# Loading a tile's rows apart from its expert's weights, with more weight places in the last batch and a sum by blocks

### What is the reference?

```python
# a selective scan (Mamba), once forward and once over the reversed rows, D_INNER 256, D_STATE 16
xn = layernorm(x) * gamma + beta
x1 = layernorm(2 * x + mamba_f(xn) + mamba_b(xn[:, ::-1])[:, ::-1])
# 8 experts; each row uses its best two, weighted by a softmax over these two
top_vals, top_idx = top_k(x1 @ Wg + bg, 2)
w = softmax(top_vals)
h = x1 @ W0[e] + b0[e]                # 128 -> 512
g = silu(x1 @ W1[e] + b1[e])          # 128 -> 512
y = (h * g) @ W2[e] + b2[e]           # 512 -> 128
out = layernorm(x1 + sum of w * y over the two chosen experts)
```

### What was edited?

The load of a tile's rows becomes an event of its own (`xs_load`), listed ahead of the tile's weights, with its own semaphore; the transposes wait for it, and the product `g` waits for the weights. In the last batch W0 and W1 rotate through nine places: the four of before and the five buffers in which the scan held its rows. The 16 gathers are ordered by block of rows with a semaphore for each block, and the sum of the outputs is eight events, one for each block, at steps 44 to 58 instead of one at step 58. Behind the scan ScalarE reloads its table for exponentials only ahead of what uses it.

```diff
-OUT_COMBINE = 58
+COMBINE = {44 + 2 * i: i for i in range(BLK)}
...
+            ffn_at(start_of(u - 2) + 3 + j if u > 1 else start_of(-1) - 1 + 2 * u + j, "xs_load", 2 * u + j)
             ffn_at(start_of(u - 1) - 1 + j, "tile_load", 2 * u + j)
...
+def tile_weights():
+    used, places = {}, []
+    for q in range(B):
+        for i in range(TILES):
+            at = len(places)
+            nth = i % (ROWS + W_RING)
+            if q < B - 1:
+                place = at % W_RING
+            elif nth < ROWS:
+                place = W_RING + nth
+            else:
+                place = nth - ROWS
+            uses = used.setdefault(place, [])
+            places.append((place, len(uses), uses[-1] if uses else None))
+            uses.append(at)
+    return places
...
+            def xs_load(q, i):
+                at = tile_index(q, i)
+                slot = at % RING
+                if i == 0:
+                    sp.wait_ge(scattered, 16 * 2 * BLK * (q + 1))
+                if at >= RING:
+                    q0, i0 = divmod(at - RING, TILES)
+                    sp.wait_ge(scratch_ready, TILE_AT["fold", q0, i0 // 2 - 1] + 1)
+                sp.dma_start(xs[:, slot, :], x_sorted[q % 2][i * P:(i + 1) * P, :]).then_inc(xs_loaded[slot], 16)
...
             def tile_load(q, i):
...
                 if at >= RING:
                     down_left(sp, *divmod(at - RING, TILES))
-                if at >= W_RING:
-                    sp.wait_ge(scratch_ready, TILE_AT["h", *divmod(at - W_RING, TILES)] + 1)
+                if prior is not None:
+                    sp.wait_ge(scratch_ready, TILE_AT["h", *divmod(prior, TILES)] + 1)
+                elif place >= W_RING:
+                    sp.wait_ge(product_ready, B * STEPS)
...
-                            pe.wait_ge(tile_loaded[at % RING], 16 * TILE_DMAS * (at // RING + 1))
+                            pe.wait_ge(xs_loaded[at % RING], 16 * (at // RING + 1))
...
+                    if name == "g":
+                        place, nth_use, _ = W_PLACES[at]
+                        pe.wait_ge(w_loaded[place], 16 * W_DMAS * (nth_use + 1))
...
                     elif name == "root":
+                        if b >= B:
+                            exp_ln_tables()
                         root(b, *arg)
...
-                        if follower[0] != "zsilu":
+                        if follower[0] != "zsilu" and b < B:
                             exp_ln_tables()
...
-            def combine(q):
-                dve.wait_ge(gathered, 16 * 2 * BLK * (q + 1))
...
+            def combine(q, i):
+                dve.wait_ge(gathered[i], 16 * 2 * (q + 1))
+                link(dve.scalar_tensor_tensor(x1[:, q % 2, i, :], y_back[:, i, :], weight1[:, q % 2, i:i + 1],
+                                              x1[:, q % 2, i, :], ALU.mult, ALU.add))
+                ins = dve.scalar_tensor_tensor(x1[:, q % 2, i, :], y_back[:, BLK + i, :], weight2[:, q % 2, i:i + 1],
+                                               x1[:, q % 2, i, :], ALU.mult, ALU.add)
```

More of the change, by code:

```diff
@@ L33 @@
 RING = 6
-TILE_DMAS = 5
+W_DMAS = 4
 ROWS3 = 3 * HB
@@ L182, in slot_events @@
         events.append((ROUTE[k][0], -1, ROUTE[k][1]))
-    if k == OUT_COMBINE:
-        events.append(("combine", -2))
+    if k in COMBINE:
+        events.append(("combine", -2, COMBINE[k]))
     events += [e for e in NORMS.get(k, []) if e[0] != "root"]
@@ L189, in slot_events @@
         events.append(("scatter", -1, SCATTER[k]))
-    return events + ffn_slot(k, "tile_load") + ffn_slot(k, "y_store")
+    return events + ffn_slot(k, "xs_load") + ffn_slot(k, "tile_load") + ffn_slot(k, "y_store")
 ITERATION = [e for k in range(STEPS) for e in slot_events(k)]
@@ L269, in tile_before @@
     return (q, i - 2) if i > 1 else (q - 1, TILES - 1 - i)
+def tile_weights():
[14 more added lines that the diff above has]
+    return places
+W_PLACES = tile_weights()
 def tiles_in(u):
@@ L417, in build @@
             sem(n) for n in ("x1_ready", "gap_ready", "ratio_ready", "comb_ready"))
-        chosen_ready, slots_ready, scattered, gathered, combined = (
-            sem(n) for n in ("chosen_ready", "slots_ready", "scattered", "gathered", "combined"))
-        tile_loaded = [sem(f"tile_loaded_{i}") for i in range(RING)]
+        chosen_ready, slots_ready, scattered, combined = (
+            sem(n) for n in ("chosen_ready", "slots_ready", "scattered", "combined"))
+        gathered = [sem(f"gathered_{i}") for i in range(BLK)]
+        xs_loaded = [sem(f"xs_loaded_{i}") for i in range(RING)]
+        w_loaded = [sem(f"w_loaded_{i}") for i in range(W_RING + ROWS)]
         y_stored = [sem(f"y_stored_{i}") for i in range(2)]
@@ L489, in tile_index, with w_of @@
             return q * TILES + i
+        def w_of(at, name):
+            place = W_PLACES[at][0]
+            if place < W_RING:
+                return (w1 if name == "g" else w0)[:, place, :]
+            return rows_bc[:, place - W_RING, 0 if name == "g" else 1, :]
         def row(q, k):
@@ L514, in _ @@
                              y_back[:, 0:1, :].to_broadcast([P, TILES, D])).then_inc(zeroed, 16)
-            def tile_load(q, i):
+            def xs_load(q, i):
                 at = tile_index(q, i)
@@ L520, in tile_load @@
                     sp.wait_ge(scattered, 16 * 2 * BLK * (q + 1))
+                if at >= RING:
+                    q0, i0 = divmod(at - RING, TILES)
+                    sp.wait_ge(scratch_ready, TILE_AT["fold", q0, i0 // 2 - 1] + 1)
+                sp.dma_start(xs[:, slot, :], x_sorted[q % 2][i * P:(i + 1) * P, :]).then_inc(xs_loaded[slot], 16)
+            def tile_load(q, i):
+                at = tile_index(q, i)
+                slot = at % RING
+                place, nth, prior = W_PLACES[at]
+                done = w_loaded[place]
+                if i == 0:
                     sp.wait_ge(slots_ready, q + 1)
@@ L525, in tile_load @@
                     down_left(sp, *divmod(at - RING, TILES))
-                if at >= W_RING:
-                    sp.wait_ge(scratch_ready, TILE_AT["h", *divmod(at - W_RING, TILES)] + 1)
+                if prior is not None:
+                    sp.wait_ge(scratch_ready, TILE_AT["h", *divmod(prior, TILES)] + 1)
+                elif place >= W_RING:
+                    sp.wait_ge(product_ready, B * STEPS)
                 e = sp.value_load(expert[0:1, q % 2, i:i + 1], min_val=0, max_val=E - 1)
[L529 to L533, removed]
+                sp.dma_start(w_of(at, "g"), a["W1"][bass.ds(e, 1), :, :].rearrange("o d h -> d (o h)")).then_inc(done, 16)
+                sp.dma_start(bias[:, slot, :], bias_rows[bass.ds(e, 1), :, :].rearrange("o r c -> r (o c)")).then_inc(done, 16)
+                sp.dma_start(w_of(at, "h"), a["W0"][bass.ds(e, 1), :, :].rearrange("o d h -> d (o h)")).then_inc(done, 16)
+                sp.dma_start(w2[:, slot], a["W2"][bass.ds(e, 1), :, :].rearrange("o (j p) d -> p (o j) d", p=P)).then_inc(done, 16)
             def y_store(q, u):
@@ L538, in y_store @@
                 if u == 0 and q > 1:
-                    sp.wait_ge(gathered, 16 * 2 * BLK * (q - 1))
+                    sp.wait_ge(combined, q - 1)
                 down_left(sp, q, 2 * u)
@@ L568, in _ @@
                         sp.dma_start(out_rows[q], x1[:, q % 2]).then_inc(stored, 16)
+                    elif name == "xs_load":
+                        xs_load(q, *arg)
                     elif name == "tile_load":
@@ L718, in scratch_tile @@
                             at = tile_index(q, t)
-                            pe.wait_ge(tile_loaded[at % RING], 16 * TILE_DMAS * (at // RING + 1))
+                            pe.wait_ge(xs_loaded[at % RING], 16 * (at // RING + 1))
                             mm = pe.transpose(bank[:, (2 + t % 2) * P:(3 + t % 2) * P], xs[:, at % RING, :], ident[:])
                 elif name in ("g", "h"):
-                    slot = tile_index(q, s) % RING
+                    at = tile_index(q, s)
+                    slot = at % RING
+                    w, part = w_of(at, name), 0 if name == "g" else 1
+                    if name == "g":
+                        place, nth_use, _ = W_PLACES[at]
+                        pe.wait_ge(w_loaded[place], 16 * W_DMAS * (nth_use + 1))
                     bank_wait(pe, TILE_AT["fold", q, s // 2 - 1])
                     claim()
-                    w, part = (w1, 0) if name == "g" else (w0, 1)
                     pe.matmul(bank, bias[:, slot, part * P:(part + 1) * P], which[:], start=True, stop=False,
@@ L728, in scratch_tile @@
                     for j in range(HB):
-                        mm = pe.matmul(bank[:, j * P:(j + 1) * P], w[:, tile_index(q, s) % W_RING, j * P:(j + 1) * P],
+                        mm = pe.matmul(bank[:, j * P:(j + 1) * P], w[:, j * P:(j + 1) * P],
                                        xsT[:, s // 2 % 2, s % 2, :], start=False, stop=(j == HB - 1),
@@ L1036, in gather @@
```

(15 more changed lines are left out.)

### What did one profiled run look like?

How to read it: one execution, slowest core, us unless ns; L and a number is a source line. 1 busy time by engine, 2 the same in 40 slices (tenths; PEclk the granted TensorE clock), 3 DMA queues, 4 the chain that set the end, 5 groups by cost and what they waited for, 6 DMA issues and landing times. The chain is left out here.

```text
span 2743.8 us, 43340 instructions
## 1 busy us (share of the span) xinstructions
PE 2314.7 (84%) x13802; PEld 1684.4 (61%) x13802; DVE 2023.9 (74%) x2869; ACT 1958.7 (71%) x3540; POOL 1931.5 (70%) x1135
## 2 busy tenths in 40 slices
PE   4878677998989899888999899889989889878773
PEld 2555445766666666656666666666667666666563
DVE  3899986788778887688777887788877897783121
ACT  4878666787777777778777777778777777764442
POOL 2999688766877687865978678876879669782202
PEclk8999888999999999989999899999999999998986
DMA  4444335655565555655566555565556555655552
GB/s 137 159 149 164 111 126 180 204 187 172 187 200 188 171 194 194 191 181 172 185 200 196 180 175 185 188 207 175 173 185 209 170 179 180 208 182 154 163 148 68
DMA packets 325651, 478.54 MB, mean 174 GB/s; under 512 B 32024, under 2 KB 207408, under 8 KB 325424
## 3 DMA queue, kind: packets, MB, share of 16 engines
q1 hardware_dynamic: 317232, 458.97, 52.0%
q0 software_dynamic: 8192, 16.79, 1.9%
HBM read 445.82 MB, written 29.83 MB: 173 GB/s over the span
## 5 line engine op out<-in xcount | busy, mean ns | idle before, releaser
L1006 POOL TENSOR_TENSOR state<-state,rows_bc 128x1024 f32<-128x1024 f32 x512 | 1207.7, 2360 | 359.4 <-DVE last L1173 231.1
L600 PE MATMUL y_acc<-ident,state 128*128 128x128 f32 x4096 | 568.5, 285 | 79.4 <-POOL state L1006 79.3
L600 PEld LDWEIGHTS y_acc<-ident,state 128*128 128x128 f32 x4096 | 505.6, 148 | 205.1 <-POOL state L1006 115.2
L1165 DVE TENSOR_TENSOR_SCAN state<-decay,last,drive 128x512 f32<-128x512 f32 x400 | 497.7, 1272 | 71.5 <-DVE drive L1142 32.4
L1165 DVE TENSOR_TENSOR_SCAN state<-decay,drive 128x512 f32<-128x512 f32 x400 | 475.0, 1213 | 37.9 <-ACT decay L778 26.3
L729 PE MATMUL scratch<-xsT,w 128*128 128x128 f32 x2944 | 474.4, 310 | 0.0
L729 PEld LDWEIGHTS scratch<-xsT,w 128*128 128x128 f32 x2944 | 399.0, 210 | 102.1 <-issue 102.1
L995 POOL TENSOR_TENSOR drive<-dtu,rows_bc 128x512 f32<-128x512 f32 x288 | 367.6, 1276 | 94.3 <-DMA rows_bc<-bc_rows 72.7
L766 ACT ACTIVATE decay<-dt,a_neg 128x512 f32<-128x512 f32 x512 | 364.6, 713 | 5.5 <-POOL dt L1013 4.2
L1142 DVE TENSOR_TENSOR drive<-dtu,rows_bc 128x512 f32<-128x512 f32 x512 | 348.8, 681 | 16.2 <-DMA rows_bc<-bc_rows 13.2
L595 PE MATMUL y_acc<-nulls 128*128 128x512 bf16 x960 | 308.0, 405 | 0.0
(11 more groups left out here) (148 smaller groups left out, 3168.7 us busy)
## 6 DMA issues: line engine op xcount, KB each, us to landing
rows_bc<-bc_rows SPq DMA_DIRECT2D x512, 512.0 KB, 4.4
w<-in_W SPq DMA_DIRECT2D x552, 256.0 KB
xs<-x_sorted SPq DMA_DIRECT2D x184, 64.0 KB
y_sorted<-ys SPq DMA_DIRECT2D x88, 128.0 KB, 3.7
xn<-in_x SPq DMA_DIRECT2D x8, 512.0 KB, 6.1
res<-in_x SPq DMA_DIRECT2D x8, 512.0 KB, 8.4
out<-x SPq DMA_DIRECT2D x8, 512.0 KB, 5.3
x_sorted<-y_back SPq DMA_DIRECT2D x2, 1472.0 KB, 9.1
```

The costliest lines, as they stand in the source:

```text
L600: mm = pe.matmul(y_acc[:, i, h * P:(h + 1) * P], state[:, k % 4, h, i * P:(i + 1) * P], ident[:], start=False, stop=(n == N - 1), is_trans ...
L1006: pool.tensor_tensor(state[:, k % 4], state[:, k % 4], rows_bc[:, row(q, k), 1:2, :].to_broadcast([P, NH, CH]), ALU.mult).then_inc(product ...
L1165: dve.tensor_tensor_scan(state[:, k % 4, h, :], decay, drive, last[:, n, h:h + 1] if s % NC else 0.0, ALU.mult, ALU.add).then_inc(scan_rea ...
```

### How fast was the old version?

| | before |
|---|---|
| median of the runs | 2746.88 us |
| profiled execution's own time | 2745.54 us |
| its span | 2743.8 us |
| TensorE busy | 2314.7 us (84%) |
| VectorE busy | 2023.9 us (74%) |
| ScalarE busy | 1958.7 us (71%) |
| GpSimd busy | 1931.5 us (70%) |
| mean granted clock, 100 to 2400 us | 0.92 |
| mean granted clock, 2500 to 2700 us | 0.85 |

### Faster or slower?

Change in run time: -1.7%.

The changed kernel takes 2701.48 us, the median of four runs (2698.87 to 2703.0), against 2747.35 us of the runs of before beside them: a ratio of 0.9832, with a 95% interval of 0.9815 to 0.9849, or some 46 us less.

A forecast was written before the change was run, and what follows sets the result against it. Behind the scan, in the last 290 us, weight loads were taken to set the expert units' pace. Gains of 36 + 5 + 4 + 4 = 49 us gave 2,698 us, range 2,680 to 2,718.

The forecast's parts named there:

- the last 290 us: Stretch after 2,440 us where nothing covers the expert units and the weight load sets the pace; the change acts there.
- The gain of the units: Last batch's eleven units: transposes no longer wait for weights, 12.2 us a unit falls to 8.9 us, 36 us less.
- half-clock stretches: Units' multiplies at half the granted clock, 2.08 us for eight; most come after waits, so most were expected to go.
- The stretch between the scan and the first unit: Units left from the batch before lose waits at the transposes, 5 us; the first unit's loads come some 4 us earlier.
- Nine places: Last batch's weight buffers: nine places instead of four let a load start about a unit earlier, within the 36 us.
- The end: Sum of expert outputs behind the last gather: block by block, two of 16 stay behind it, 4 us less.
- The scan, put at nothing either way: Within the scan the sum moves from one burst to eight small ones, put at no gain and no loss.
- strongest way to the other side: Each of eight small sums stalls the scan 1.2 us in six iterations, 58 us: 2,756 us; chance of slower 0.02.

### Why was the prediction right, and which of its terms were not?

**The main cause.** The kernel became faster because TensorE's transposes of a tile's rows no longer wait for that tile's weights. Before, these waits came to 36.5 us, all of them from 2440 us on. In the changed kernel a unit of two tiles of the last batch lasts 8.2 us on average (89.9 us for eleven) instead of 12.2 us. With only that wait put back, nine weight places kept, the kernel took 2736.1 us instead of 2701.5 us, a unit lasted 10.9 us, and waits of 2 to 4 us were there again. All else that the change holds stayed in that run, and left it some 13 us under the 2749.0 us of the runs of before beside it.

**The time.** The prediction was 2,698 us with a range of 2,680 to 2,718 us; 2701.5 us was measured. It put the change's effect into the last 290 us, where no scan covers the expert units, and that holds for the gain: all of it is behind the scan (264 us by the scan's last gate product), 61 us in the traces.

**The gain of the units was sized too small.** 8.9 us a unit and 36 us of gain were forecast, 8.2 us and 44 us came. The waits inside the eleven units summed to 24.2 us in the trace of before; the other 20 us, an estimate, go with the clock. The forecast left some of the half-clock stretches in, and none was left: the granted clock was 0.83 to 0.90 between 2600 and 2660 us before, and 1.00 from 2540 to 2660 us after, at which eight multiplies take 1.16 us instead of 2.08 us (its upper level, 2.4 GHz, and its lower, 1.2 GHz). Before, the low stretches followed the waits for weights (2.46 us ahead of one of them, 4.52 us ahead of another), and with the wait put back they returned: 0.84 from 2600 to 2640 us. The Trainium skill's page "TensorE: Matmul & The Clock Gate", section "HAM oscillation — how this bites in real kernels", tells of a kernel in which waits for loads slow the clock again and again; this trace agrees, with 0.83 to 0.90 where TensorE waited and 1.00 where it did not.

**The stretch between the scan and the first unit.** The prediction put 5 us there for the units left over from the batch before and 4 us for earlier loads; the two together came to 13.1 us (80.1 us before, 66.9 us after). With the wait at the transposes put back the stretch took 74.1 us, so 7 us of the 13 are this wait's; what gave the other 6 us was not taken apart.

**Nine places.** The prediction named them as a part of the gain, since a load can start about a unit earlier. That step fell: with four places in the last batch the kernel took 2703.7 us (2701.5 us with nine), and a unit 8.33 us as with nine. Where the product `g` is the first to need the weights, a load on four places had time enough. While the transposes wait for weights, more places may still count: with nine places and that wait a unit lasted 10.9 us, not the 12.2 us of before, but what else in the change gave of this was not separated.

**The end.** 4 us were forecast for summing the outputs block by block as they land, 3.7 us came, and went again with the sum in one burst (49.6 us behind the last transpose, as before).

**The scan, put at nothing either way.** This is the term that failed. The scan ended 18.4 us later. The sum adds each block's rows in two operations. The first took 1578 ns on average, where both took 347 or 348 ns in a run whose addend was read from PSUM; the 128 operations took 131.3 us of VectorE instead of 45.4 us. With the sum in one burst again the kernel took 2685.9 us and the scan's last gate product came at 2476.7 us instead of 2498.4 us; with the addend from PSUM (the rows not added) it came at 2452.3 us and the kernel took 2652.6 us. So the cause is the operation's two tensors in SBUF beside GpSimd's multiplies: it is held until GpSimd pauses, once per block instead of once per burst. The prediction had the stall as its strongest way to the other side, 1.2 us for each small sum, and gave it a chance of 0.02. The holds were longer, about 1.8 us a block ((131.3 - 45.4) / 48 blocks beside the scan), 86 us in all. Of these some 46 us reached the scan's end, by the run with the addend from PSUM (2498.4 against 2452.3 us); what the rest ran beside was not traced. Against the kernel before only 18.4 us are left, because its bursts lengthened the scan as well. The Trainium skill's page "SBUF — State Buffer", section "Who interferes with whom", says that an instruction of VectorE with two SBUF inputs contends with one of GpSimd that reads SBUF, and that the ports they share are an exclusive lock; the 1578 ns against 347 ns agree.

The prediction's time came out near for two errors that offset each other: the gain behind the scan was 61 us, not 49 us, and the scan gave 18 us of it back.

**What stays open.** The table loads that ScalarE no longer makes were not tried by themselves; they were part of the run with the wait put back, and so of its 13 us at most, net of what the scan lost there. What the sum by blocks would give with its rows in SBUF but out of GpSimd's way was not tried either.

### What carries over to other kernels?

Give each load its own semaphore and let each operation wait only for what it reads: a transpose that waited for weights it did not need held the whole engine in its order, cost the waits themselves, and then the clock. More buffers showed no gain once the wait stood at the right place (2703.7 us with four, 2701.5 us with nine). Before a sum is cut into small pieces between other work, look at whether it reads two tensors from SBUF while GpSimd works: each piece then pays for the hold anew (131.3 us of VectorE for the sum in 64 pairs, 45.4 us in eight bursts).

### What did the runs show of the hardware?

In these traces a VectorE operation with two tensors in SBUF was not let in between two operations of GpSimd that followed each other without a gap. In the changed kernel an operation of the sum, 0.35 us long where GpSimd does not multiply, began at 2410.74 us and took 3.11 us. It was held past the end of one GpSimd operation (2410.11 + 2.36 = 2412.47 us) to the end of the next (2413.69 us).

The last of the six bursts of before was held past three, up to 5.0 us for its first operation; the five others took 5.55 us, 1.1 us more than unheld. GpSimd's timeline of before shows the three in a row (the second of the first line's two, and the two below), while VectorE's burst has begun at 2445.29 us and takes 9.08 us instead of 4.42 us:

```profile
2441.95 4.67 POOL L1006 TENSOR_TENSOR state<-state,rows_bc 128x1024 f32<-128x1024 f32 x2
2446.57 1.27 POOL L995 TENSOR_TENSOR drive<-dtu,rows_bc 128x512 f32<-128x512 f32 x1
2447.81 2.34 POOL L1006 TENSOR_TENSOR state<-state,rows_bc 128x1024 f32<-128x1024 f32 x1
```

```profile
2445.29 9.08 DVE L1215 SCALAR_TENSOR_TENSOR x<-y_back,weight,x 128x128 f32<-128x128 f32 x16
```

Beside GpSimd's gathers it was not held: an operation that began at 2582.15 us, within a gather issue from 2581.99 to 2582.93 us, took 0.35 us. GpSimd's multiplies of the state kept their length through all of this (2360 ns on average before, 2359 ns after): in these traces the hold shows in VectorE's operations alone.
